# Four graph layers on eight cores: how stacked q and k reach their tiles, and where the V projections stand

## The chip, the cores and the metric

One Trainium2 chip, all 8 cores, each with one element of the batch and no exchange between them. The metric is the device time of the slowest core in microseconds. The runs before gave a median of 597.62 us.

## What is computed

Four layers follow one another on x (1024 rows x 256) with one adjacency matrix (1024 x 1024) per core. Layers 0, 2 and 3 hold the attentions on which this case turns; the kernel calls them attention a = 0, 1, 2. Layer 1 is a single-head graph attention.

```python
# layer 0 (layers 2 and 3 alike, with an output projection, norms, and in layer 2 a feed-forward part)
Q = (x @ W_q + b_q).reshape(B, N, 8, 32)
K = (x @ W_k + b_k).reshape(B, N, 8, 32)
V = (x @ W_v + b_v).reshape(B, N, 8, 32)
scores = einsum('bihd,bjhd->bhij', Q, K) / sqrt(32)
scores = scores + (a[:, :, None] + c[:, None, :] + b_g + log(adjacency + EPS))[:, None]
out = einsum('bhij,bjhd->bihd', softmax(scores), V) + x
```

## The kernel before

All engines run programs of their own, written out by hand, that meet at semaphores. SP issues every DMA, in order, and its waits hold up all that stands behind them in its queue.

**Projections.** q and k are made transposed: 8 pieces a layer, each of one `(g, m, h)` (head group of four heads, q or k, half of the 1024 columns), in the order of `QK` (L129 to L131). TensorE sums six f16 products (each float32 value is a high and a low f16 part, three terms, two chunks of 128) into one of the four banks of `bank_sc` (`pe_qk`, L468). ScalarE copies the high part into `parts`, VectorE the remainder (`dve_split_qk`, L568) and counts it in `v_lo`. V is made in four pieces of two row tiles each (`pe_v`, L476), 12 matmuls a piece, also in `bank_sc`; VectorE adds the bias row and writes `v_sb` (`dve_take_rows`, L578).

**Stacking.** The scores need, for each head, 32 rows of q high, q high, q low and k high, k low, k high on partitions 0 to 95 (`q_cat`, `k_cat`; `PART_ROWS`, L374). But a piece in `parts` has four heads on 128 partitions, in the order head, dimension. Class `Stacker` moves them: `out` (L386) waits for the split, stores both parts into the DRAM tensor `spill`, and `back` (L395) waits until the store has landed and loads three times 32 partitions x 4 heads. In layer 0 (L598 to L613) this is interleaved with the loads of adjacency tiles; in layers 2 and 3 `sp_stack_parts` (L405) does it: 6 stores and 18 loads.

**Attention.** 64 units, one per head and row tile of 128, eight of a group. Step s of TensorE (L804): turn the probabilities of unit s - 3 (two times four 128 x 128 transposes into the three banks of `bank_tr`, ordered by the ring `turn`), then the scores of unit s + 1 (two matmuls, L791), and from s = 11 on products with V of an earlier group (L828). The scores of unit u >= 2 wait until VectorE has taken unit u - 2's. VectorE (L1250): `biased` (L1193: scores plus the log adjacency tile, and the row's least value) and one half of the turned probabilities (L1247). ScalarE: exp (L1071) and the other half (L1038). The scores of unit 0 wait for the first group's `cat_in`, for the split of q/k piece 7 (L785) and for the last V piece (L786). TensorE's program calls `pe_v` whole just ahead of each `attention` (L920, L978, L1015). The pieces `(1, 0, 1)` (k, group 0, second half: piece 4 in layers 2 and 3, piece 2 in layer 0) must be stacked before unit 0. The regions `xT` and `parts` lie in the same memory as `pt`, where turned probabilities go.

Of the kernel before, what the change touches and what calls it, by code (L numbers as in the profile page):

```python
# [28 lines left out]
LAG = 3  # L29
PROBS = 4  # L30
# [71 lines left out]
def turn_ring():  # L102
# [3 lines left out]
    def attention(a):  # L106
        for s in range(LAST_STEP + 1):
# [34 lines left out]
def projections(ring, layer):  # L142
# [17 lines left out]
    for i in range(4):  # L160
        ring.add((layer, "v", i), "dve")
# [66 lines left out]
def graph_layers(nc, t):  # L228
# [42 lines left out]
    spill = nc.dram_tensor("spill", (2, 2, 2, P, N), F16, kind="Internal").ap()  # L271


# [44 lines left out]
    parts_out = [sem("q_parts_out"), sem("k_parts_out")]  # L318
# [58 lines left out]
    CAT_DMAS_FIRST = (6, 9)  # L377
    SBQ_DONE, KW_DONE, WG_DONE = 5, 5 + DC, 5 + 3 * DC

    class Stacker:  # L380


        def __init__(self, sp, layer, stacks):
            self.sp, self.layer, self.outs = sp, layer, [3 * stacks, 3 * stacks]
# [20 lines left out]
    def sp_stack_parts(sp, layer, stacks):  # L405

        both, stack = (0, 1), Stacker(sp, layer, stacks)
        stack.out(0, 0, (0,))
        stack.out(1, 0, (0,))
        stack.back(0, 0, (0,))  # L410
        stack.back(1, 0, (0,))
        stack.out(1, 0, (1,))
        stack.out(0, 0, (1,))
        stack.back(1, 0, (1,))
# [45 lines left out]

    def pe_rows_product(pe, ring, key, lhs, rhs, chunks=DC):

        out = pe_bank(pe, ring, key)
        for n in range(2):
            last = pe_accumulate(pe, out[:, n * D:(n + 1) * D], lambda s, c: lhs(n, s, c), rhs, chunks)
        last.then_inc(pe_dense, 1)
# [9 lines left out]
    def pe_v(pe, ring, a):  # L476

        for i in range(4):
            pe_rows_product(pe, ring, (STACK[a], "v", i),
                            lambda n, s, c: xT[:, s, c, (2 * i + n) * P:(2 * i + n + 1) * P],  # L480
                            lambda s, c: w_qkv[a][:, 2, s, c, :])
# [103 lines left out]
    with nc.allow_non_contiguous_dma(reason="packed vectors, once"), nc.Block() as block:  # L585
        @block.sync
        def _(sp):
# [10 lines left out]
            both, stack = (0, 1), Stacker(sp, 0, 0)  # L598
            stack.out(0, 0, (0,))
            stack.out(1, 0, (0,))  # L600
            stack.out(1, 0, (1,))
            stack.out(0, 0, (1,))
            sp_load_adj(sp, 0)
            stack.back(0, 0, (0,))
            stack.back(1, 0, both)
            sp_load_adj(sp, 1)
            stack.back(0, 0, (1,))
            for w in range(2):
                stack.out(w, 1, both)
            sp_load_adj(sp, 2)  # L610
            for w in range(2):
                stack.back(w, 1, both)
# [5 lines left out]
            for pair in range(1, 4 * PAIRS - 1):  # L618
# [11 lines left out]
                if pair == 2 * PAIRS:  # L630
                    sp_stack_parts(sp, 2, 1)
                if pair == 3 * PAIRS:
                    sp_stack_parts(sp, 3, 2)
# [921 lines left out]
```

## Time and profile before

| | |
|---|---|
| runs shown | 596.59, 597.62, 619.04 us |
| median | 597.62 us |
| profiled execution | 595.6 us |
| its span (slowest core) | 593.8 us |
| spans of the 8 cores | 588.3 to 593.8 us |
| TensorE, VectorE, ScalarE, GpSimd busy | 94%, 81%, 75%, 31% |
| starts of the scores of attentions 1, 2, 3 | 32.74, 242.30, 447.57 us |
| DMA: moved in all, HBM written | 43.62 MB, 7.34 MB |

The span is from the first to the last instruction of the core; the run's time has some 2 us around it. Busy shares are averages over stages with different limits, so a change in one stage is read from that stage's rows. TensorE's granted clock is given as a share of full speed: 1.00 is 2.4 GHz, 0.50 is 1.2 GHz.

### The profile page before, as it was taken

The numbers are of one execution on the slowest core, as the hardware profiler recorded it, in microseconds if no ns is written. First come the engines' busy times: TensorE is split into PE (matmuls) and PEld (weight loads), VectorE is DVE, ScalarE is ACT, GpSimd is POOL, SyncE is SP. The second block draws the span as 40 slices with busy tenths as digits, with TensorE's granted clock in tenths as the row PEclk, the third lists the DMA queues.
The fourth block names the chain that finished last, engine by engine and source line by source line (L and its number), as shares of the span: only waits on it lengthen the run. The fifth ranks groups of instructions, "written<-read, shape, count | busy, mean of one in ns | idle before, by whom it ended". The sixth has DMA issues, their size and how long they took to land.

```text
span 593.8 us, 11759 instructions; the slowest of 8 cores (588.3 to 593.8 us)
## 1 busy us (share of the span) xinstructions
PE 556.0 (94%) x4538; PEld 375.7 (63%) x4538; DVE 482.6 (81%) x900; ACT 447.4 (75%) x773; POOL 182.7 (31%) x136
## 2 busy tenths in 40 slices
PE   6988999999997998889999999899997899999994
PEld 4555666666676874566676666556865566667662
DVE  4689999999759977699989998573267998998986
ACT  4479999998735545599989898495156998998970
POOL 1022827262533417844445230220150030300001
PEclk8889999999999998799999999999997999999999
DMA  8895403030202324712020200200057020200002
GB/s 235 231 272 193 132 11 125 19 108 20 72 1 85 128 72 124 191 42 72 1 72 2 64 9 10 64 1 1 1 146 208 1 73 1 72 2 1 3 1 71
DMA packets 21222, 43.62 MB, mean 73 GB/s; under 512 B 2224, under 2 KB 9136, under 8 KB 20912
## 3 DMA queue, kind: packets, MB, share of 16 engines
q1 hardware_dynamic: 21168, 42.89, 24.7%
q8 instruction: 36, 0.59, 0.4%
q14 instruction: 18, 0.15, 0.1%
HBM read 35.54 MB, written 7.34 MB: 72 GB/s over the span
## 4 chain that ended last, share of the span: by engine, by line
PE 63%; DVE 12%; ACT 10%; issue 7%; DMA 5%; SPq 1%; POOL 1%; DVEq 0%; POOLq 0%; ACTq 0%
PE bank_tr L800 25%; PE bank_o L828 14%; PE bank_sc L791 11%; PE bank_sc L454 10%; ACT probs L1071 4%; DVE probs L1193 3%; DMA spill<-pt 2%; DVE pt L1247 2%; ACT pt L1038 2%; PE bank_tr L864 2%; DVE probs L1409 2%; DMA k_cat<-spill 1%; DMA pt<-in_x_cols 1%; ACT pt L499 1%; ACT pt L500 1%
## 5 line engine op out<-in xcount | busy, mean ns | idle before, releaser
L1193 DVE CUSTOM_DVE_ANT_0 probs<-bank_sc,ring_adj 128x1024 f32<-128x1024 f32 x192 | 232.7, 1215 | 6.0 <-PE bank_sc L791 6.0
L1071 ACT ACTIVATE probs<-probs,low_units 128x1024 f32<-128x1024 f32 x192 | 220.7, 1149 | 22.0 <-DVE low_units L1193 19.6
L800 PE MATMUL bank_tr<-ident,probs 128*128 128x128 f32 x1600 | 223.4, 280 | 8.3 <-ACT probs L1134 3.3
L800 PEld LDWEIGHTS bank_tr<-ident,probs 128*128 128x128 f32 x1600 | 183.7, 143 | 70.3 <-issue 32.2
L1247 DVE COPY pt<-bank_tr 128x512 f32<-128x512 f32 x192 | 132.0, 688 | 30.1 <-PE bank_tr L800 27.3
L1038 ACT ACTIVATE pt<-bank_tr 128x512 f32<-128x512 f32 x208 | 122.3, 592 | 23.9 <-PE bank_tr L800 22.9
L791 PE MATMUL bank_sc<-k_cat,q_cat 96*128 96x512 f16 x384 | 117.8, 390 | 10.7 <-DMA k_cat<-spill 6.3
L828 PE MATMUL bank_o<-pt,v_sb 128*32 128x256 f32 x1536 | 101.5, 385 | 1.7 <-ACT pt L1038 1.7
L828 PEld LDWEIGHTS bank_o<-pt,v_sb 128*32 128x32 f32 x1536 | 40.9, 109 | 54.2 <-issue 34.8
L791 PEld LDWEIGHTS bank_sc<-k_cat,q_cat 96*128 96x128 f16 x384 | 37.4, 100 | 19.0 <-DVE low_units L1193 7.4
L676 POOL TENSOR_SCALAR ring_adj<-ring_adj 128x1024 f32<-128x1024 f32 x8 | 22.0, 2766 | 69.8 <-DMA ring_adj<-in_adj 69.8
L709 POOL TENSOR_TENSOR small<-small,vec 128x4 f32<-128x4 f32 (+1 forms) x7 | 6.9, 979 | 117.3 <-DVE small L1295 117.3
L454 PE MATMUL bank_sc<-pt,w_qkv 128*128 128x512 f16 x144 | 36.4, 413 | 3.4 <-DVE w_qkv L1356 3.0
L1071 ACT ACTIVATION_READ_ACCUMULATOR probs<-probs,low_units 128x1 f32 x192 | 37.3, 194 | 0.0
L702 POOL TENSOR_TENSOR ring_adj<-ring_adj,col_row 128x1024 f32<-128x1024 f32 x8 | 19.0, 2374 | 49.9 <-ACT col_row L1030 49.8
L493 ACT ACTIVATE pt<-bank_sc,vec 128x512 f16<-128x512 f32 x24 | 16.4, 687 | 22.4 <-PE bank_sc L454 22.4
L426 POOL TENSOR_TENSOR ring_adj<-ring_adj,col_row 128x1024 f32<-128x1024 f32 x7 | 16.6, 2376 | 52.8 <-ACT ring_adj L1026 52.8
L726 POOL TENSOR_TENSOR x_sb<-x_sb,rows 128x512 f32<-128x512 f32 x12 | 15.8, 1341 | 44.5 <-PE bank_sc L440 36.2
L454 PEld LDWEIGHTS bank_sc<-pt,w_qkv 128*128 128x128 f16 x144 | 14.6, 104 | 23.3 <-issue 6.7
L551 DVE TENSOR_TENSOR pt<-pt 128x512 f16<-128x512 f32 x24 | 18.5, 777 | 13.0 <-ACT pt L500 12.9
L956 PE MATMUL bank_sc<-v_sb,pt 128*128 128x256 f32 x128 | 29.0, 379 | 0.0
L499 ACT ACTIVATE pt<-bank_sc,vec 128x512 f16<-128x512 f32 x24 | 17.5, 731 | 14.9 <-PE bank_sc L454 7.6
(111 smaller groups left out, 565.4 us busy)
## 6 DMA issues: line engine op xcount, KB each, us to landing
ring_adj<-in_adj SPq DMA_DIRECT2D x32, 512.0 KB, 5.2
staged<-in_w_late SPq DMA_DIRECT2D x15, 256.0 KB, 2.8
spill<-pt SPq DMA_DIRECT2D x12, 256.0 KB, 3.7
k_cat<-spill SPq DMA_DIRECT2D x12, 256.0 KB, 6.5
spill<-pt SPq DMA_DIRECT2D x6, 512.0 KB, 7.2
q_cat<-spill SPq DMA_DIRECT2D x18, 128.0 KB, 4.0
q_cat<-spill SPq DMA_DIRECT2D x9, 256.0 KB, 4.6
k_cat<-spill SPq DMA_DIRECT2D x12, 128.0 KB, 3.8
```

What stands on the lines that cost most here:

```text
L454: last = pe.matmul(out, lhs(l, c), rhs(r, c), start=(k == 0), stop=(k == len(steps) - 1))
L499: act.activation(hi, bank_sc[:, ring.bank(key), :], func, **kw)
L676: pool.tensor_scalar(tile, tile, ADJ_MIN, None, ALU.max).then_inc(p_clip, 1)
L702: pool.tensor_tensor(tile, tile, gate, ALU.add).then_inc(p_bias, 1)
L791: last = pe.matmul(bank_sc[:, 2 * (u % 2) + h2, :], q_cat[0:ROWS, h, tile * P:(tile + 1) * P], k_cat[0:ROWS, h, h2 * HALF:(h2 + 1) * HALF] ...
L800: last = pe.transpose(bank_tr[:, turn.bank((*key, i)), q * P:(q + 1) * P], src[:, (4 * i + q) * P:(4 * i + q + 1) * P], ident[:, :])
L828: last = pe.matmul(bank_o[32 * j:32 * j + 32, :], v_sb[:, m, h * HD:(h + 1) * HD], pt[:, group % 2, :, m, :].rearrange("p (n j) q -> p n j ...
L956: last = pe.matmul(bank_sc[:, gat_bank(n), 0:D], gat_pt[:, n % 2, m, :], v_sb[:, m, :], start=(m == 0), stop=(m == NT - 1))
L1038: act.activation(dst, bank_tr[:, turn.bank(key), :], ACT.Copy).then_inc(turn_free["act"], 1)
L1071: act.activation(probs[:, s % PROBS, :], probs[:, s % PROBS, :], ACT.Exp, scale=-1.0, bias=low_units[:, s % PROBS:s % PROBS + 1], accum_ou ...
L1193: dve.tensor_tensor_reduce(probs[:, u % PROBS, :], bank_sc[:, 2 * (u % 2):2 * (u % 2) + 2, :], ring_adj[:, tile % 4, :], -1.0, BIG, ALU.ad ...
L1247: dve.tensor_copy(dst, bank_tr[:, turn.bank(key), :].rearrange("p (m n) -> p m n", n=P)).then_inc(turn_free["dve"], 1)
```

## The change

The columns of the q and k weights (and their biases) are permuted on the host (`by_dim`) so that a piece has its 128 partitions in the order dimension, head. Then 128 source partitions read in order are just 32 partitions x 4 heads of the destination, and one DMA reads `parts` and writes `q_cat` or `k_cat` directly (`Stacker.move`): the tensor `spill`, its stores and the waits on them are gone. There are three DMAs a piece, as with the loads before; in layer 0 they stand in a new order among the adjacency loads.

The V projections leave the space ahead of the attention. They get keys in the ring `turn`, so banks of `bank_tr`, and stand in the attention: V piece 0 before the scores of unit 0, pieces 1, 2 and 3 behind the scores of units 1, 2 and 3. VectorE takes piece 0 before its first step and the others behind `biased` of steps 1, 2, 3. The scores of unit 0 no longer wait for V.

```diff
 def turn_ring():
     def attention(a):
+        for i in range(V_PIECES):
+            ring.add((a, "V", i), "dve")
...
 def projections(ring, layer):
...
-    for i in range(4):
-        ring.add((layer, "v", i), "dve")
...
-    CAT_DMAS_FIRST = (6, 9)
+    CAT_DMAS_FIRST = (9, 9)
...
-        def out(self, w, g, halves):
+        def move(self, w, g, halves):
             sp = self.sp
             sp.wait_ge(v_lo, max(dense.lo_done[self.layer, "qk", QK[self.layer].index((g, w, h))] for h in halves))
             n = slice(halves[0] * HALF, (halves[-1] + 1) * HALF)
-            sp.dma_start(spill[w, g][:, :, n].rearrange("s p n -> p s n"), parts[:, w, :, g, n]
-                         ).then_inc(parts_out[w], 16)
-            self.outs[w] += 1
-
-        def back(self, w, g, halves):
-            sp = self.sp
-            n = slice(halves[0] * HALF, (halves[-1] + 1) * HALF)
-            sp.wait_ge(parts_out[w], 16 * self.outs[w])
             for r, part in enumerate(PART_ROWS[w]):
-                sp.dma_start((q_cat, k_cat)[w][32 * r:32 * r + 32, HG * g:HG * g + HG, n],
-                             spill[w, g, part][:, n].rearrange("(j d) n -> d j n", j=HG)
+                sp.dma_start((q_cat, k_cat)[w][32 * r:32 * r + 32, HG * g:HG * g + HG, n], parts[:, w, part, g, n]
                              ).then_inc(cat_in[g if (w, halves) != (0, (1,)) else 1], 16)
...
+    def sp_stack_parts(sp, layer):
+        both, stack = (0, 1), Stacker(sp, layer)
+        stack.move(0, 0, (0,))
+        stack.move(1, 0, (0,))
+        stack.move(1, 0, (1,))
+        stack.move(0, 0, (1,))
         for w in range(2):
-            stack.back(w, 1, both)
+            stack.move(w, 1, both)
...
+    def pe_v(pe, a, i):
+        key = (a, "V", i)
+        turn.wait_free(pe, key, turn_free)
+        pe_two_tiles(pe, bank_tr[:, turn.bank(key), :], lambda n, s, c: xT[:, s, c, (2 * i + n) * P:(2 * i + n + 1) * P],
+                     lambda s, c: w_qkv[a][:, 2, s, c, :], DC).then_inc(pe_turn, 1)
...
# SP, layer 0
-            stack.out(0, 0, (0,))
-            stack.out(1, 0, (0,))
-            stack.out(1, 0, (1,))
-            stack.out(0, 0, (1,))
+            stack.move(0, 0, (0,))
+            stack.move(1, 0, (0,))
             sp_load_adj(sp, 0)
-            stack.back(0, 0, (0,))
-            stack.back(1, 0, both)
+            stack.move(1, 0, (1,))
             sp_load_adj(sp, 1)
-            stack.back(0, 0, (1,))
-            for w in range(2):
-                stack.out(w, 1, both)
+            stack.move(0, 0, (1,))
             sp_load_adj(sp, 2)
             for w in range(2):
-                stack.back(w, 1, both)
+                stack.move(w, 1, both)
             sp_load_adj(sp, 3)
...
# GpSimd, ahead of the split of the last layer's q/k/v weights
-                        pool.wait_ge(pe_dense, dense.filled((0, "v", 3)))
+                        pool.wait_ge(pe_turn, turn.filled((0, "V", V_PIECES - 1)))
...
# TensorE
                     pe.wait_ge(v_lo, dense.lo_done[STACK[a], "qk", 7])
-                    pe.wait_ge(dense_free["dve"], dense.nth[dense.index[(STACK[a], "v", 3)]])
...
             def attention(a, meanwhile):
+                pe_v(pe, a, 0)
                 scores(a, 0)
...
                         scores(a, s + 1)
+                    if s + 1 < V_PIECES:
+                        pe_v(pe, a, s + 1)
...
-            pe_v(pe, dense, 0)
...
# VectorE
+            def take_v(a, i):
+                key = (a, "V", i)
+                row = (first_rows[:, R_BV0:R_BV0 + 1], rows[:, R_BV1:R_BV1 + 1], rows[:, R_BV2:R_BV2 + 1])[a]
+                dve.wait_ge(pe_turn, turn.filled(key))
+                dve.tensor_tensor(v_sb[:, 2 * i:2 * i + 2, :],
+                                  bank_tr[:, turn.bank(key), :].rearrange("p (n d) -> p n d", n=2),
+                                  row.to_broadcast([P, 2, D]), ALU.add).then_inc(turn_free["dve"], 1)
+
             def attention(a, meanwhile):
+                take_v(a, 0)
                 for s in range(LAST_STEP + 1):
                     if s < UNITS:
                         biased(a, s)
+                    if 0 < s < V_PIECES:
+                        take_v(a, s)
...
-            for i in range(2):
-                dve_take_rows(dve, dense, (0, "v", i), i, first_rows[:, R_BV0:R_BV0 + 1])
             soul_bias(0)
-            for i in range(2, 4):
-                dve_take_rows(dve, dense, (0, "v", i), i, first_rows[:, R_BV0:R_BV0 + 1])
...
+def by_dim(w):
+    return w.reshape(-1, DC, HG, HD).transpose(0, 1, 3, 2).reshape(-1, D)
```

The last lines of the four-piece V work of layers 2 and 3 go in the same way from TensorE's and VectorE's programs. The host applies `by_dim` to the q and k weights and biases before they are laid out.

## Rows read from the trace of the kernel before

**Rows 1.** The page, first part: busy us (share of the span) and instructions of each engine

```profile
PE 556.0 (94%) x4538; PEld 375.7 (63%) x4538; DVE 482.6 (81%) x900; ACT 447.4 (75%) x773; POOL 182.7 (31%) x136
```

**Rows 2.** Chain that ended last, starts of attentions 2, 3: start us, us, what

```profile
232.96 4.96 DMA spill<-pt
...
238.76 3.49 DMA k_cat<-spill
...
437.06 5.25 DMA spill<-pt
...
443.16 4.37 DMA k_cat<-spill
```

**Rows 3.** Timeline of TensorE: start us, us, engine, line, operation [idle before <-releaser]

```profile
25.39 6.48 PE L454 MATMUL bank_sc<-w_qkv,pt 128*128 128x256 f16 x48
32.74 1.21 PE L791 MATMUL bank_sc<-k_cat,q_cat 96*128 96x512 f16 x4 [0.88 <-DVE v_sb L581]
...
235.14 5.40 PE L454 MATMUL bank_sc<-w_qkv,pt 128*128 128x256 f16 x48
242.30 1.04 PE L791 MATMUL bank_sc<-k_cat,q_cat 96*128 96x512 f16 x4 [1.76 <-DMA k_cat<-spill]
...
439.19 5.40 PE L454 MATMUL bank_sc<-w_qkv,pt 128*128 128x256 f16 x48
447.57 1.04 PE L791 MATMUL bank_sc<-k_cat,q_cat 96*128 96x512 f16 x4 [2.98 <-DMA k_cat<-spill]
```

**Rows 4.** Timeline of VectorE around the starts of the three attentions

```profile
26.32 0.75 DVE L574 SCALAR_TENSOR_TENSOR pt<-bank_sc,vec,pt 128x512 f16<-128x512 f32 x1 [0.83 <-ACT pt L493]
...
28.75 0.69 DVE L581 TENSOR_TENSOR v_sb<-bank_sc,pt 128x512 f32<-128x512 f32 x1 [0.88 <-PE bank_sc L454]
29.36 1.28 DVE L1348 SCALAR_TENSOR_TENSOR ring_adj<-ring_adj,small,col_row 128x1024 f32<-128x1024 f32 x1
...
33.58 1.23 DVE L1193 CUSTOM_DVE_ANT_0 probs<-bank_sc,ring_adj 128x1024 f32<-128x1024 f32 x1 [0.98 <-PE bank_sc L791]
...
41.21 1.21 DVE L1193 CUSTOM_DVE_ANT_0 probs<-bank_sc,ring_adj 128x1024 f32<-128x1024 f32 x1
...
236.06 0.75 DVE L574 SCALAR_TENSOR_TENSOR pt<-bank_sc,vec,pt 128x512 f16<-128x512 f32 x1 [0.55 <-ACT pt L493]
...
243.04 1.23 DVE L1193 CUSTOM_DVE_ANT_0 probs<-bank_sc,ring_adj 128x1024 f32<-128x1024 f32 x1 [1.77 <-PE bank_sc L791]
...
251.43 1.21 DVE L1193 CUSTOM_DVE_ANT_0 probs<-bank_sc,ring_adj 128x1024 f32<-128x1024 f32 x1
...
254.91 1.21 DVE L1193 CUSTOM_DVE_ANT_0 probs<-bank_sc,ring_adj 128x1024 f32<-128x1024 f32 x1
...
256.05 0.69 DVE L1247 COPY pt<-bank_tr 128x512 f32<-128x512 f32 x1
...
440.11 0.75 DVE L574 SCALAR_TENSOR_TENSOR pt<-bank_sc,vec,pt 128x512 f16<-128x512 f32 x1 [0.54 <-ACT pt L493]
...
448.22 1.23 DVE L1193 CUSTOM_DVE_ANT_0 probs<-bank_sc,ring_adj 128x1024 f32<-128x1024 f32 x1 [2.90 <-PE bank_sc L791]
...
456.45 1.21 DVE L1193 CUSTOM_DVE_ANT_0 probs<-bank_sc,ring_adj 128x1024 f32<-128x1024 f32 x1
```

**Rows 5.** All that touches k_cat: time of its loads from issue to landing

```profile
DMA to landing us min/median/max: 2.6/5.2/7.8
```

**Rows 6.** Timelines of ScalarE and SP (first attention), and of GpSimd (second)

```profile
26.19 1.14 ACT L1026 ACTIVATE ring_adj<-ring_adj,vec 128x1024 f32<-128x1024 f32 x1
31.78 1.15 ACT L1026 ACTIVATE ring_adj<-ring_adj,vec 128x1024 f32<-128x1024 f32 x1 [4.45 <-DMA ring_adj<-in_adj]
...
13.95 3.85 SPq L391 DMA_DIRECT2D spill<-pt  x4
...
238.91 2.35 POOL L702 TENSOR_TENSOR ring_adj<-ring_adj,col_row 128x1024 f32<-128x1024 f32 x1
```

**Rows 7.** Windows: us, busy of PE, PEld, DVE, ACT, POOL, then PEclk, DMA share, GB/s

```profile
244.00:250.60 6.60, 6.16 (x23) 4.19 (x24) 5.71 (x11) 5.86 (x11) 6.44 (x5) 0.50 0.72 233
```

More of the change, by code:

```diff
@@ L29 @@
 LAG = 3
+V_PIECES = NT // 2
 PROBS = 4
@@ L268, in graph_layers @@
     o_T = staged[:, LATE_SLOTS - 1, :].rearrange("p (c n) -> p c n", c=DC)
-    spill = nc.dram_tensor("spill", (2, 2, 2, P, N), F16, kind="Internal").ap()
     flat = pt[:, :, :, :, :].rearrange("p a b c d -> p (a b c d)")
@@ L376, in graph_layers, with __init__ @@
     STACK_DMAS = 9
-    CAT_DMAS_FIRST = (6, 9)
+    CAT_DMAS_FIRST = (9, 9)
     SBQ_DONE, KW_DONE, WG_DONE = 5, 5 + DC, 5 + 3 * DC
     class Stacker:
-        def __init__(self, sp, layer, stacks):
-            self.sp, self.layer, self.outs = sp, layer, [3 * stacks, 3 * stacks]
-        def out(self, w, g, halves):
+        def __init__(self, sp, layer):
+            self.sp, self.layer = sp, layer
+        def move(self, w, g, halves):
             sp = self.sp
@@ L459, in pe_product, with pe_two_tiles, pe_rows_product @@
         pe_accumulate(pe, pe_bank(pe, ring, key), lhs, rhs, chunks).then_inc(pe_dense, 1)
-    def pe_rows_product(pe, ring, key, lhs, rhs, chunks=DC):
-        out = pe_bank(pe, ring, key)
+    def pe_two_tiles(pe, out, lhs, rhs, chunks):
         for n in range(2):
             last = pe_accumulate(pe, out[:, n * D:(n + 1) * D], lambda s, c: lhs(n, s, c), rhs, chunks)
-        last.then_inc(pe_dense, 1)
+        return last
+    def pe_rows_product(pe, ring, key, lhs, rhs, chunks=DC):
+        pe_two_tiles(pe, pe_bank(pe, ring, key), lhs, rhs, chunks).then_inc(pe_dense, 1)
     def pe_qk(pe, ring, a, pieces):
@@ L474, in pe_qk @@
                        lambda s, c: xT[:, s, c, h * HALF:(h + 1) * HALF])
[L476 to L481, printed above, removed]
+    def pe_v(pe, a, i):
[3 more added lines that the diff above has]
+                     lambda s, c: w_qkv[a][:, 2, s, c, :], DC).then_inc(pe_turn, 1)
     def act_evacuate(act, ring, key, dst, func=ACT.Copy, **kw):
@@ L597, in _ @@
             sp.dma_start(x_sb[:, :, :], t["x_rows"]).then_inc(x_in, 16)
[L598 to L602, printed above, removed]
+            both, stack = (0, 1), Stacker(sp, 0)
+            stack.move(0, 0, (0,))
+            stack.move(1, 0, (0,))
             sp_load_adj(sp, 0)
-            stack.back(0, 0, (0,))
-            stack.back(1, 0, both)
+            stack.move(1, 0, (1,))
             sp_load_adj(sp, 1)
-            stack.back(0, 0, (1,))
-            for w in range(2):
-                stack.out(w, 1, both)
+            stack.move(0, 0, (1,))
             sp_load_adj(sp, 2)
             for w in range(2):
-                stack.back(w, 1, both)
+                stack.move(w, 1, both)
             sp_load_adj(sp, 3)
@@ L630, in _ @@
                 if pair == 2 * PAIRS:
-                    sp_stack_parts(sp, 2, 1)
+                    sp_stack_parts(sp, 2)
                 if pair == 3 * PAIRS:
-                    sp_stack_parts(sp, 3, 2)
+                    sp_stack_parts(sp, 3)
             for start, end in ((0, 4), (4, 6), (6, NT)):
@@ L977, in _ @@
             pe_qk(pe, dense, 1, range(4, 8))
-            pe_v(pe, dense, 1)
             def up(pieces):
@@ L1454, in _ @@
             dve_split_qk(dve, dense, 1, range(X_HALF_AT[2], 8))
-            for i in range(4):
-                dve_take_rows(dve, dense, (2, "v", i), i, rows[:, R_BV1:R_BV1 + 1])
             dve.wait_ge(v_normed, NT)
@@ L1496, in _ @@
             dve_split_qk(dve, dense, 2, range(2, 8))
-            for i in range(4):
-                dve_take_rows(dve, dense, (3, "v", i), i, rows[:, R_BV2:R_BV2 + 1])
             def scale_first():
@@ L1530 @@
     a = {name: np.asarray(value) for name, value in inputs.items()}
-    qkv = [[chunked(a[f"L0_gnn_W_{n}"]) for n in "qkv"], [chunked(a[f"L2_gnn_W{n}"]) for n in "qkv"],
-           [chunked(a[f"L3_gnn_W{n}"].T) for n in "qkv"]]
+    of_layer = [[a[f"L0_gnn_W_{n}"] for n in "qkv"], [a[f"L2_gnn_W{n}"] for n in "qkv"],
+                [a[f"L3_gnn_W{n}"].T for n in "qkv"]]
+    qkv = [[chunked(by_dim(w_q)), chunked(by_dim(w_k)), chunked(w_v)] for w_q, w_k, w_v in of_layer]
     late = {"fc": chunked(a["L1_gnn_fc_w"].T), "qkv1": np.stack(qkv[1], 1), "up": chunked(a["L2_gnn_Wf1"]),
             "down": chunked(a["L2_gnn_Wf2"]), "qkv2": np.stack(qkv[2], 1)}
-    vectors = [a[source].reshape(-1)[-n * P:] for _, source, n in COL_SOURCES if n > 1]
+    vectors = [(by_dim(a[source]) if name[:2] in ("bq", "bk") else a[source]).reshape(-1)[-n * P:]
+               for name, source, n in COL_SOURCES if n > 1]
     scalars = [np.broadcast_to(a[source].reshape(1, 1), (P, 1)) for _, source, n in COL_SOURCES if n == 1]
```

6 lines of the change are left out of this document (removed).

## The prediction

> **What bounds the kernel now.** I read the page's busy shares first: TensorE is busy 94% of the span, VectorE 81%, ScalarE 75% [rows 1]. That says that TensorE sets the pace, but it is an average over an attention's steady part, where its products fill it, and its start, where they don't. So I next read the chain that ended last around the three places where an attention starts (u = 0 of `scores`), as there the change works. In the second attention (a = 1) the chain is a run of two transfers: at 232.96 SP issues the store of the k half `(w, g, h) = (1, 0, 1)` into DRAM, it lands 4.96 us later, SP issues three loads back, the last at 238.76, and it lands after 3.49 us [rows 2]. In the third (a = 2) the same pair takes 5.25 and 4.37 us, from 437.06 on [rows 2]. Then TensorE's timeline: its V products (48 matmuls, 5.40 us) stand ahead of the scores and end long before, and it sits idle 1.76 and 2.98 us for `k_cat` [rows 3]. So the V products there cost nothing: they hide in the transfer. In the first attention it is otherwise: the V products (6.48 us, at a lower clock) run until 31.9, and the scores start at 32.74, 0.88 us after, released by the last V rows that VectorE copies [rows 3]. No transfer binds there.
>
> Last, VectorE's timeline at these starts, because the first units of an attention are paced by it: a `biased` step takes it 1.14 us (254.91 to 256.05) and a copy of a 128x512 tile from PSUM 0.61 (28.75 to 29.36), 1.75 a unit [rows 4], while TensorE has gaps. From unit 12 on the products with V join and TensorE is the bound again, so what shifts the first twelve units shifts the rest.
>
> **The transfer, attentions 2 and 3.** Removed: the store, its landing, and SP's wait on it (6 stores and as many waits per attention). What stays is three DMAs per piece of q or k with the same destination rows, now read from `parts`. SP meets the k half at the same time as before, since its wait is the same `v_lo`; ahead of it on SP stand six moves instead of a mix of stores and loads, and they are issued by the time piece 4 is split. The last of the three is issued 0.85 us after the first can go (238.76 less 237.91) [rows 2]. Its landing time from inside SBUF is not in this trace. Bounds from the nearest rows: loads into `k_cat` land after 2.6 us at least and 7.8 at most [rows 5]. I take the value of the very same destination at the same place, 3.49 and 4.37, as only the source differs. So the k half is there at 232.96 + 0.85 + 3.49 = 237.3 instead of 242.3, and at 437.06 + 0.86 + 4.37 = 442.3 instead of 447.6.
>
> Is anything else later than that? `scores(a, 0)` now follows one V piece (5.40 / 4 = 1.35 us) after the q and k products: 235.14 + 1.35 = 236.5, and 439.19 + 1.35 = 440.5 [rows 3]. It also waits for the split of the last q/k piece, which VectorE ends at 236.06 + 0.75 = 236.8 and 440.11 + 0.75 = 440.9 [rows 4]. Both are earlier, by 0.5 us and 1.4. So the transfer still ends last, and the start moves by 5.0 us in attention 2 and 5.3 in attention 3. In attention 2, tile 17 of the adjacency is ready at 238.91 + 2.35 = 241.3 [rows 6]; unit 4 needs it at about 245, 3.7 us of cover.
>
> The Trainium skill ("DMA: Bandwidth & Descriptors", on the anatomy of one DMA) puts a transfer at about 2.0 us plus its bytes over 436 GB/s, most of the 2 us being the receipt from the target memory, HBM the heaviest. By it an estimate for 384 KB would be 2.9 us, and the split of the last piece would then end last; this is the second rival's result. The 4.96 and 3.49 us here lie above it.
>
> **The first attention.** The scores no longer wait for four V pieces. VectorE's order becomes: splits until 26.32 + 0.75 = 27.07, then the bias of tile 0, then V piece 0, then `biased(0)`. The bias needs ScalarE's logarithm, which ends at 26.19 + 1.14 = 27.33 [rows 6], and takes 1.28; V piece 0 takes 0.61 [rows 4]. So `biased(0)` starts at 27.35 + 1.28 + 0.61 = 29.25 instead of 33.58: 4.3 us. TensorE has V piece 0 and the scores done by 25.5 + 1.6 + 0.6 = 27.7 [rows 3]. SP had met the four splits of group 0 by 13.95 + 3.85 = 17.8 [rows 6]; it issues the moves of the k halves by about 18, and even at the 7.8 us of the slowest load [rows 5] they are there by 26, before 27.1. The second tile's logarithm waited 4.45 us for its adjacency load [rows 6]; that load now stands behind no wait for a store.
>
> **What the V pieces cost in their new place.** Three pieces now stand between the first scores, on TensorE 3 x 1.35 us, on VectorE 3 x 0.61 = 1.83 us. VectorE is what paces these units, so its share counts, less the gaps that it had there. From `biased(0)` to `biased(5)` it now has five steps, three V copies and two probability copies: 5 x 1.14 + 5 x 0.61 = 8.75 us. Before it took 251.43 - 243.04 = 8.39, 456.45 - 448.22 = 8.23, and 41.21 - 33.58 = 7.63 [rows 4]. The loss is 0.4, 0.5 and 1.1 us. TensorE fits under it if its clock stays up: two scores 0.9, V1, scores 2, V2, scores 3, V3 and the turning of unit 0 end 6.7 us after the start, VectorE's third V copy at 7.1. In the first attention V pieces take 1.6 and `scores(2)` waits for the bias, so I add 0.4: 1.5 in all. Before, part of the gap was TensorE's clock: it stood at 0.50 of full speed from 244 to 250.6 [rows 7], after the idle stretch. In the new order TensorE idles for 0.8 us in attention 2 and 1.8 in attention 3, and then has V pieces to work on, so I take it as staying at 2.4 GHz.
>
> **Sum.** First attention 4.3 - 1.5 = 2.8; second 5.0 - 0.4 = 4.6; third 5.3 - 0.5 = 4.8; together 12.2 us. The other parts cost nothing: the permutation of weights is on the host, the PSUM banks of the V pieces are the three of the turning ring, free at that point, and a bank of it is waited for only behind VectorE's own copies, counted above. GpSimd's wait at the late weights moves with V3 and falls in a stretch where it idles. The profiled execution took 595.6 us (span 593.8), so the sum gives 583.4 for such a one. The median of the runs shown is 2.0 us higher, 597.6, so the time to expect is 585.4; I write 585.
>
> **Rivals.**
> *A: as summed*, 585, own range 583.5 to 587. Chance 0.45.
> *B: the move inside SBUF lands sooner*, as it reads SBUF where the load read DRAM and no stores share the engines. At the row's lowest, 2.6 us, it lands at 236.4 and 440.5, and the split of piece 7 decides instead: 0.5 and 1.4 us more, 583. For it: the stores beside the loads are gone. Against it: the destination rows and their 1 KB runs are the same. Chance 0.25.
> *C: the clock falls and the V pieces run at 1.2 GHz.* At half speed for 6.6 us TensorE does 3.3 us less, of which 0.4 lie under VectorE: 2.9 us an attention. One attention gives 588, all three 594; I name 590. For it: the idle 1.8 us in attention 3 is as long as the 1.76 after which the clock fell in attention 2 [rows 3, 7]. Against it: there a second gap of 0.99 us followed, which V1 now fills. Chance 0.2.
> *D: a transfer from SBUF to SBUF is slow*, if reading and writing SBUF hinder each other. Two starts each lose what it exceeds 3.9 us by: time = 585 + 2 (t - 3.9). It undoes the gain at t = 10.2 us for the last of three DMAs, and makes the kernel slower by over 2% at 16. The store (a read of SBUF) took 5 and the load (a write) 3.5, so even both one after the other, 8.5 us, gives 594. Chance 0.08 that it lands between 6 and 10 (589 to 597), 0.02 that it is beyond and slower than before: 600 and over.
>
> **How the numbers follow.** The likeliest is A, 585. The range takes in A, B and most of C: 582 to 591. It is faster by over 2% (about what a measurement of this kernel can tell from no change) below 585.7: all of B, 0.25, and about 0.3 of A's 0.45, as its centre lies at 2.04%: 0.55. Slower by over 2% only at D's far end: 0.02. The rest, 0.43, is within 2%.
>
> **What would show it.** No DMA named `spill`; the wait of TensorE for `k_cat` gone or under 1 us in attention 2 and under 2 in attention 3; scores of attention 2 starting 5 us plus the first attention's 2.8 earlier, near 234.5, and of attention 3 near 434.9; the V matmuls in four groups of 12 between scores; `biased(0)` to `biased(5)` 8.8 us; a granted clock of 1.00 in the first ten us of attentions 2 and 3. A clock of 0.50 there says C. A landing over 5 us says D. If the starts moved as said and the end did not, a later wait took it, and the steady part would show a new gap on TensorE.

## The result, and the profile after

The changed kernel takes 586.94 us (median of 4 runs, 585.15 to 589.13), the one before 598.0 (median of 4, 619.04 left out of the ratio): ratio 0.9832 [0.9801, 0.9862], so it is faster, by somewhat less than 2%. The forecast was 585 with a range of 582 to 591. By these medians 11.1 us are gained, where the sum had said 12.2. The profiled execution took 586.06 us where before it was 595.6, 9.5 us less, and the span of its slowest core is 584.0 for 593.8. In some executions of any kernel here some cores show a lower granted clock and the time is longer; ratios leave these out.

The page of the changed kernel, busy us (share of the span) and instructions of each engine, which answers [rows 1]; then the moves, with their size and the median us from issue to landing:

```profile
PE 548.4 (94%) x4538; PEld 372.9 (64%) x4538; DVE 481.7 (82%) x900; ACT 448.5 (77%) x773; POOL 183.2 (31%) x136
...
q_cat<-pt SPq DMA_DIRECT2D x18, 128.0 KB, 3.8
k_cat<-pt SPq DMA_DIRECT2D x18, 128.0 KB, 3.8
q_cat<-pt SPq DMA_DIRECT2D x9, 256.0 KB, 8.9
k_cat<-pt SPq DMA_DIRECT2D x9, 256.0 KB, 11.7
```

The counts of instructions stand as they were and the shares within two points, so the shares say nothing of the change. The second block does: no `spill` is left, the 128 KB moves land in 3.8 us, and the 256 KB ones take 8.9 and 11.7 us, more than any load into `k_cat` took before [rows 5]. The chain of work that ended last, at the starts of attentions 2 and 3 (start us, us, what), answers [rows 2]:

```profile
231.79 0.76 DVE pt L558
232.56 0.55 SPq L389
233.11 0.04 issue
233.15 0.61 SPq L389
233.76 0.04 issue
233.80 3.54 DMA k_cat<-pt
237.34 0.05 issue
237.38 0.62 PE bank_sc L769 x2
238.02 1.23 DVE probs L1171
...
440.39 11.49 DMA k_cat<-pt
451.88 0.05 issue
451.92 0.62 PE bank_sc L769 x2
```

In attention 2 one transfer stands where two stood: the split ends, SP issues three moves, the last at 233.80, and it lands 3.54 us later. In attention 3 the chain goes past the start and hangs on something that the forecast did not have: one k move of 256 KB that takes 11.49 us, for which a product of unit 8 waits. TensorE's timeline shows both places, and where the V products now stand (last in a line: idle before it and who ended it), to be held against [rows 3]:

```profile
234.75 1.47 PE L435 MATMUL bank_tr<-w_qkv,pt 128*128 128x256 f16 x12
237.38 1.04 PE L769 MATMUL bank_sc<-k_cat,q_cat 96*128 96x512 f16 x4 [1.16 <-DMA k_cat<-pt]
238.25 1.48 PE L435 MATMUL bank_tr<-w_qkv,pt 128*128 128x256 f16 x12
239.57 0.60 PE L769 MATMUL bank_sc<-k_cat,q_cat 96*128 96x512 f16 x2
...
251.76 0.61 PE L769 MATMUL bank_sc<-k_cat,q_cat 96*128 96x512 f16 x2 [1.32 <-DMA k_cat<-pt]
...
437.09 1.04 PE L769 MATMUL bank_sc<-k_cat,q_cat 96*128 96x512 f16 x4 [1.12 <-DMA k_cat<-pt]
...
451.92 0.61 PE L769 MATMUL bank_sc<-k_cat,q_cat 96*128 96x512 f16 x2 [1.78 <-DMA k_cat<-pt]
```

The V products come in groups of 12 matmuls at 1.47 us between scores. The first scores wait 1.16 and 1.12 us, the new waits of 1.32 and 1.78 us are at unit 8. VectorE's timeline around both starts, for [rows 4]:

```profile
235.67 0.75 DVE L558 SCALAR_TENSOR_TENSOR pt<-bank_sc,vec,pt 128x512 f16<-128x512 f32 x1 [0.54 <-ACT pt L477]
...
238.02 1.23 DVE L1171 CUSTOM_DVE_ANT_0 probs<-bank_sc,ring_adj 128x1024 f32<-128x1024 f32 x1 [1.00 <-PE bank_sc L769]
...
246.74 1.22 DVE L1171 CUSTOM_DVE_ANT_0 probs<-bank_sc,ring_adj 128x1024 f32<-128x1024 f32 x1
...
435.42 0.75 DVE L558 SCALAR_TENSOR_TENSOR pt<-bank_sc,vec,pt 128x512 f16<-128x512 f32 x1 [0.54 <-ACT pt L477]
...
437.74 1.23 DVE L1171 CUSTOM_DVE_ANT_0 probs<-bank_sc,ring_adj 128x1024 f32<-128x1024 f32 x1 [0.97 <-PE bank_sc L769]
```

`biased(0)` to `biased(5)` is 238.02 to 246.74, 8.72 us: five steps and five copies without a gap, as summed (8.75). The windows of the same core (us, busy of the five engines, PEclk, DMA share, GB/s) for [rows 7]:

```profile
434.00:440.00 6.00, 4.88 (x37) 3.30 (x35) 4.36 (x6) 3.67 (x5) 0.94 (x1) 1.00 1.05 153
440.00:446.00 6.00, 5.89 (x48) 4.72 (x47) 6.00 (x13) 4.88 (x11) 0.00 (x0) 1.00 1.06 130
446.00:452.00 6.00, 3.85 (x28) 2.73 (x27) 5.77 (x10) 5.97 (x10) 0.00 (x0) 1.00 0.74 92
```

The granted clock is 1.00 (2.4 GHz) in these windows, and the DMA engines are full for twelve microseconds at only 130 to 153 GB/s (a share a little over 1 is how the profile shows full engines).

**Over all eight cores.** I read the same marks on every core, from VectorE's timelines, and took medians. The wait is from the end of the last q/k split to `biased(0)`; the others are the time from `biased(0)` to a later `biased`:

| us, median of 8 cores | wait 2 | wait 3 | 0 to 5, a = 1 / 2 | 0 to 8 | 0 to 12 | 0 to 60 |
|---|---|---|---|---|---|---|
| before | 5.90 | 5.84 | 7.68 / 7.15 | 12.99 / 12.68 | 19.48 / 19.17 | 116.63 / 116.34 |
| after | 1.65 | 1.61 | 8.72 / 8.72 | 14.43 / 14.71 | 20.88 / 21.16 | 117.65 / 117.93 |

So an attention's start gains 4.2 us in both, and the rest gives back 1.0 and 1.6. In attention 1 `biased(0)` moves from 32.30 to 29.14, `biased(60)` from 149.95 to 147.00, and the last q/k split of attention 2 comes 2.9 us earlier (237.18 to 234.25). Together 2.9 + 3.2 + 2.6 = 8.7 us, of the 9.25 by which the median core's span fell (592.30 to 583.05).

The medians hide one thing. The clock is 1.00 at the starts of attentions 2 and 3 on all eight cores, where in the kernel before it fell to 0.50 there on seven and on four. But it falls behind the new wait at unit 8 on some cores: 4 and 6 in attention 1, 3 in attention 2, 7 in attention 3. Core 4, the slowest, in attention 1, a line of TensorE and a window:

```profile
44.08 0.60 PE L769 MATMUL bank_sc<-k_cat,q_cat 96*128 96x512 f16 x2 [1.89 <-DMA k_cat<-pt]
46.00:48.00 2.00, 2.00 (x11) 1.74 (x10) 1.73 (x3) 1.89 (x4) 1.35 (x2) 0.50 0.99 380
```

These cores need some 1 us more to unit 60 than the others of the same attention (116.83 and 117.20 for 115.57 to 115.96; 118.75 for 117.59 to 117.90; 118.87 for 117.89 to 118.05).

### The profile page after: what moved, and what is told of

Its sections match the earlier page's. It is cut to its first block, busy times and chain, and to the rows that moved or that the text cites. A ratio compares the mean times of both kernels' runs of the same rounds, so it can differ in the third digit from the quotient of the medians.

```text
span 584.0 us, 11746 instructions; the slowest of 8 cores (580.7 to 584.0 us)
## 1 busy us (share of the span) xinstructions
PE 548.4 (94%) x4538; PEld 372.9 (64%) x4538; DVE 481.7 (82%) x900; ACT 448.5 (77%) x773; POOL 183.2 (31%) x136
## 4 chain that ended last, share of the span: by engine, by line
PE 63%; DVE 12%; ACT 8%; issue 7%; DMA 6%; SPq 2%; POOL 1%; POOLq 0%; DVEq 0%; ACTq 0%
PE bank_tr L778 25%; PE bank_o L809 15%; PE bank_sc L769 10%; PE bank_sc L435 10%; DMA k_cat<-pt 5%; ACT probs L1049 3%; DVE probs L1171 2%; DVE pt L1225 2%; PE bank_tr L845 2%; DVE probs L1395 2%; SPq L389 2%; DMA pt<-in_x_cols 1%; ACT pt L483 1%; ACT pt L1016 1%; ACT pt L484 1%
## 5 line engine op out<-in xcount | busy, mean ns | idle before, releaser
L778 PE MATMUL bank_tr<-ident,probs 128*128 128x128 f32 x1600 | 219.2, 277 | 7.3 <-ACT probs L1112 3.3
L778 PEld LDWEIGHTS bank_tr<-ident,probs 128*128 128x128 f32 x1600 | 180.7, 141 | 66.7 <-issue 33.3
L769 PE MATMUL bank_sc<-k_cat,q_cat 96*128 96x512 f16 x384 | 115.1, 382 | 8.5 <-DMA k_cat<-pt 7.3
L936 PE MATMUL bank_sc<-v_sb,pt 128*128 128x256 f32 x128 | 30.3, 392 | 0.0
## 6 DMA issues: line engine op xcount, KB each, us to landing
k_cat<-pt SPq DMA_DIRECT2D x9, 256.0 KB, 11.7
```

The costliest lines, as they stand in the source:

```text
L769: last = pe.matmul(bank_sc[:, 2 * (u % 2) + h2, :], q_cat[0:ROWS, h, tile * P:(tile + 1) * P], k_cat[0:ROWS, h, h2 * HALF:(h2 + 1) * HALF] ...
L778: last = pe.transpose(bank_tr[:, turn.bank((*key, i)), q * P:(q + 1) * P], src[:, (4 * i + q) * P:(4 * i + q + 1) * P], ident[:, :])
L936: last = pe.matmul(bank_sc[:, gat_bank(n), 0:D], gat_pt[:, n % 2, m, :], v_sb[:, m, :], start=(m == 0), stop=(m == NT - 1))
```

## Experiments

My theory after this reading: the gain is the store and its landing, and it counts only because the V products have left the front; what is lost is VectorE's and TensorE's work in the first units, and a wait at unit 8 for slow moves. The rivals: one half of the change makes the gain alone; the clock; the issue of DMAs on SP; the copies of V alone.

**The moves alone**, the V products left where they were, four pieces ahead of the scores.

```diff
-        stack.out(1, 0, (0,))
...
-        stack.back(1, 0, (0,))
...
+        stack.move(1, 0, (0,))
```

> One part alone: the direct moves, with all four V pieces ahead of the scores as before. Theory (the two parts need each other): in attentions 2 and 3 the transfer now ends before the V pieces, so the start is set by the last V copy of VectorE, about 1.0 us earlier than before in attention 2 and 2.2 in attention 3, and in attention 1 nothing changes. About 3 us in all: ratio to the kernel before 0.995. Rival (the transfer alone carries the gain): starts 4.5 to 5 us earlier each, ratio 0.985.

594.09 us, ratio 0.9940 [0.9917, 0.9963]. TensorE's timeline, attention 2:

```profile
237.29 5.40 PE L435 MATMUL bank_sc<-w_qkv,pt 128*128 128x256 f16 x48
243.57 1.02 PE L770 MATMUL bank_sc<-k_cat,q_cat 96*128 96x512 f16 x4 [0.88 <-DVE v_sb L565]
```

The first scores no longer wait for the transfer: they are released by the last V rows, on all eight cores in attentions 2 and 3. The V products, free before because they lay in the transfer, are now the wall. The time is as expected, the parts less so: the start comes 0.6 us earlier in both in the median (5.33 and 5.24 us from the last split to `biased(0)`, for 5.90 and 5.84), where 1.0 and 2.2 were expected, read from the slowest core. With no V piece between them, TensorE's gap of 0.88 us and the next of 0.99 or 0.90 were followed by a clock of 0.50 at 9 of these 16 starts, which costs this kernel a part of its gain: these cores take 116.4 to 117.5 us to unit 60, the others 115.9.

**The V pieces alone**, store and load kept.

```diff
+                pe_v(pe, a, 0)
...
+                    if s + 1 < V_PIECES:
+                        pe_v(pe, a, s + 1)
...
-            pe_v(pe, dense, 0)
```

> The other part alone: V pieces between the first scores, transfers over DRAM as before. Theory: attention 1 starts 3 us earlier; the starts of 2 and 3 still wait for the same transfer and gain nothing, while VectorE has three V copies more in the first units, 1.8 us each, so 3.0 - 3.6 = 0.6 us slower or no change, ratio 1.00. If TensorE's clock falls in the idle stretch with V pieces behind it, up to 3 us slower for each of the two: ratio 1.01. Rival (moving V pays by itself in every attention): ratio 0.99.

602.69 us, ratio 1.0065 [1.0029, 1.0101]. TensorE's timeline on core 0:

```profile
237.08 1.47 PE L455 MATMUL bank_tr<-w_qkv,pt 128*128 128x256 f16 x12
243.82 1.89 PE L794 MATMUL bank_sc<-k_cat,q_cat 96*128 96x512 f16 x4 [5.27 <-DMA k_cat<-spill]
245.50 2.77 PE L455 MATMUL bank_tr<-w_qkv,pt 128*128 128x256 f16 x12
```

The window 244 to 246 us of that core shows the granted clock:

```profile
244.00:246.00 2.00, 2.00 (x7) 0.82 (x6) 1.10 (x1) 0.00 (x0) 2.00 (x2) 0.50 0.58 155
```

With nothing to do for 5.27 us, TensorE comes back at 0.50 (1.2 GHz), and a V piece takes 2.77 us for 1.47. `biased(0)` to `biased(5)` is 10.5 us in the median where the changed kernel has 8.72. This is rival C, seen where the wait is long: the clock is 0.50 at 15 of the 16 starts of attentions 2 and 3. Alone the halves give 0.9940 and 1.0065, a product of 1.000; together 0.983. Each makes the other worth something.

**The same with TensorE kept at work in the wait**, on the V-alone kernel: extra matmuls on `ident` ahead of the scores.

```diff
+                if a:
+                    keep_warm(42)
```

> v_only with 42 matmuls of no use (128x128 float32, 0.117 us each, 4.9 us) on TensorE in attentions 2 and 3, between V piece 0 and the scores of unit 0, in the stretch in which it idles 5 to 7 us for the transfer. Theory (the first units of v_only are slow since TensorE's clock falls in that stretch and V pieces then run at 1.2 GHz): biased(0) to biased(5) falls from 10.5 to 8.72 us in attentions 2 and 3, 3.6 us in all, ratio from 1.0065 to 1.000. Rival (they are slow from the V copies or from DMA traffic): 10.5 us stays and the ratio too.

This gives no time. In the profiled execution six cores have a granted clock of 0.81 in attention 1 and the layer behind it, until 200 us, and spans of some 620 us where cores 4 and 5 have 602 and 598; in the others two to six cores are 20 us or more behind the rest, so 634.55 us can't be compared. The extra work was also mis-sized, as TensorE's timeline on core 4 shows:

```profile
238.84 9.54 PE L882 MATMUL bank_o<-ident 128*128 128x128 f32 x84
248.22 1.03 PE L794 MATMUL bank_sc<-k_cat,q_cat 96*128 96x512 f16 x4
249.09 1.48 PE L455 MATMUL bank_tr<-w_qkv,pt 128*128 128x256 f16 x12
```

42 calls are 84 passes and 9.54 us, twice my figure. What it does show: with no idle time ahead, the V piece takes 1.48 us, and all eight cores, at a clock of 1.00 by then, have 8.72 us from `biased(0)` to `biased(5)` in both attentions against 10.5 without the extra work. The V copies are the same, so they are not the cause of the 1.8 us; the clock is the likely one. But more than the clock was changed: the start also comes some 4 us later after the last split (9.65 us), when more of the transfers are over, so DMA traffic is not ruled out.

**Source in DRAM.** In attentions 2 and 3 the moves read a fixed DRAM tensor, with the same destinations, sizes and order.

```diff
+                src = fixed[:, n] if self.layer else parts[:, w, part, g, n]
```

> In layers 2 and 3 the moves read a fixed DRAM tensor of the same shape in place of the split parts; waits, destinations, sizes and order stay (so q and k of these layers are not the real ones). Theory (a source in SBUF is what makes the moves slow): SP's issue returns from 0.61 to about 0.43 us, the 256 KB DMAs land in 4 to 6 us and not 8 to 12, TensorE's wait at unit 8 goes in attentions 2 and 3, the starts come 0.5 us sooner: span about 2 us under the changed kernel's 583. Rival (the bytes and their 32-partition destinations are the limit whatever the source): landing 8 to 12 us and the wait at unit 8 as in the changed kernel.

586.93 us (2 runs), ratio 0.9818 [0.9769, 0.9867], which the times don't set apart from the changed kernel. In the profiled execution cores 1, 3 and 5 have spans of 583.8 to 584.6 us and the other five 579.4 to 580.6; why these three are late is open. The trace does set it apart. The page, DMA issues:

```profile
q_cat<-fixed SPq DMA_DIRECT2D x12, 128.0 KB, 3.9
k_cat<-fixed SPq DMA_DIRECT2D x12, 128.0 KB, 3.5
q_cat<-fixed SPq DMA_DIRECT2D x6, 256.0 KB, 6.6
k_cat<-fixed SPq DMA_DIRECT2D x6, 256.0 KB, 8.6
```

and a window of core 5, attention 3, in which only moves are under way:

```profile
442.00:444.00 2.00, 2.00 (x19) 1.61 (x18) 2.00 (x4) 1.50 (x3) 0.00 (x0) 1.00 1.06 254
```

The like window of the changed kernel, 440 to 446 us above, has 130 GB/s at the same share of 1.06. With the DRAM source the windows of core 5 around this one show 247 GB/s at 0.99 and 205 at 0.94. The Trainium skill ("SBUF — State Buffer", Door 1, the DMA port swizzle) has 32 partitions reach 8 of 16 ports; half of the 436 GB/s that it gives is an estimate of 218. The DRAM source runs near it and in two of these windows above it; the estimate is for one move, and here several are under way at once, so the measurement decides. Reading from SBUF gives some half of that, so this bound is not the one that held there. The 256 KB moves take 6.6 and 8.6 us rather than 8.9 and 11.7, and `biased(0)` to `biased(8)` is 13.94 in both attentions, where it was 14.43 and 14.71: the wait at unit 8 is the slow moves. The 128 KB moves, which gate the start, land in the same 3.5 to 3.9 us; the start comes 0.1 and 0.4 us earlier after the last split in the median (1.52 and 1.20 for 1.65 and 1.61), on cores 1, 3 and 5 later in attention 2 (2.09 to 2.21).

Two things missed. The 256 KB moves were expected to land in 4 to 6 us, so the rival, which holds their bytes and 32-partition destinations to be the limit whatever the source, is half right. And the SBUF source was thought to make SP's issue slow (0.61 us for one, where a load took 0.42 before, half of 238.76 less 237.91 [rows 2]). The issue stays at 0.58 to 0.60 with a DRAM source, so the source is not the reason. Which property of the access is stays open.

**The order of the moves.** Those that unit 8 needs go ahead of the second half of q, with a third semaphore for the latter, waited for before unit 6's turning.

```diff
         stack.move(1, 0, (1,))
+        stack.move(0, 1, (0,))
+        stack.move(1, 1, (0,))
+        stack.move(1, 1, (1,))
         stack.move(0, 0, (1,))
-        for w in range(2):
-            stack.move(w, 1, both)
+        stack.move(0, 1, (1,))
```

> The changed kernel with the moves that unit 8 needs ahead of those that only units 32 and 40 need, these waited for ahead of turning unit 6. Theory (the wait at unit 8 is a queue in the DMA engines, and it costs 0.5 to 0.8 us an attention on the path): biased(0) to biased(8) 13.95 us in all three, in place of 14.3 to 14.7, 1.5 us in all: ratio 0.981. Rival (the steady part absorbs the wait anyway): same time as the changed kernel, 0.983.

> The reordered kernel once more beside pool_bias: 0.9785, with biased(0) to biased(8) 13.95 us in all attentions; 0.002 above pool_bias by act_v's measure, the same as pool_bias if ScalarE's copies were worth nothing.

584.9 us, ratio 0.9785 [0.9753, 0.9817], and again 584.2, 0.9763 [0.9728, 0.9797]. `biased(0)` to `biased(8)` is 13.94 in every attention, as with the DRAM source. At unit 60 it is 117.61 and 117.60, where the changed kernel had 117.65 and 117.93: the wait that shows 0.5 to 0.8 us at unit 8 is worth 0.04 and 0.33 by unit 60, as the units behind it take it up: from `biased(12)` to `biased(20)` the changed kernel needs 16.44 us and this one 16.83. So most of the 1.0 to 1.6 us that the first units cost isn't this wait. On single cores it was worth more: in the profiled executions of both runs of this order the clock is not at 0.50 behind unit 8 on any core in any attention, and no core loses the 1 us. The slowest core's span lies 1.7 and 1.1 us above the median core's (means over the runs), where it is 2.3 in the changed kernel and 3.5 in the one before. By time alone the new order isn't shown to be faster: the intervals overlap.

**The changed kernel once more**, beside the next two.

> The changed kernel once more, unchanged, beside the next two: ratio to the kernel before 0.983. If the gain of the new order of moves (0.9785 in another call) was chance, this one comes to 0.979 as well; by the steps it should stay 0.003 to 0.004 above it, with biased(0) to biased(8) 14.3 to 14.7 us in attentions 2 and 3.

585.95 us, 0.9811 [0.9783, 0.9839]. This time the wait at unit 8 shows in the median in attention 3 alone (13.95 and 14.66 us to unit 8). Behind it the clock falls to 0.50 on cores 3 and 7 there, and on core 6 in attention 1.

**Two V pieces ahead of the scores** in attentions 2 and 3, in the time of the transfer.

```diff
+AHEAD = (1, 2, 2)
...
-                pe_v(pe, a, 0)
+                for i in range(AHEAD[a]):
+                    pe_v(pe, a, i)
...
-                take_v(a, 0)
+                for i in range(AHEAD[a]):
+                    take_v(a, i)
```

> The reordered kernel with V pieces 0 and 1 both ahead of the scores of unit 0 in attentions 2 and 3. TensorE idles 1.1 us there for the transfer and VectorE 1.0 us. Theory (the V copies cost the path what VectorE has no gap for): the start comes 0.2 us later, biased(0) to biased(5) falls by one copy from 8.72 to 8.12, so 0.4 us a start, 0.8 us in all: ratio 0.977. Rival (the copies are covered by the wait for TensorE): 8.7 stays and the time rises by 0.4 us.

585.29 us, 0.9794 [0.9758, 0.983]: no gain. In attention 2 it does what was expected: `biased(5)` comes after 8.20 us, and the start 0.2 us later. In attention 3 two things eat the gain. The start comes 1.1 us later after the last split (2.70 us in the median for 1.58), on core 4 as the k move lands after 4.70 us rather than 3.47; why is open. And `biased(5)` comes after 8.2 us on five cores but 9.8 on three. Core 4 is one of these, TensorE's timeline:

```profile
434.49 1.04 PE L773 MATMUL bank_sc<-k_cat,q_cat 96*128 96x512 f16 x4 [1.02 <-DMA k_cat<-pt]
436.42 0.61 PE L773 MATMUL bank_sc<-k_cat,q_cat 96*128 96x512 f16 x2 [0.90 <-DVE low_units L1179]
436.86 2.46 PE L437 MATMUL bank_tr<-w_qkv,pt 128*128 128x256 f16 x12
```

and its window:

```profile
438.00:440.00 2.00, 2.00 (x10) 1.06 (x8) 1.29 (x3) 1.93 (x4) 0.00 (x0) 0.50 1.15 158
```

A second gap of 0.90 us follows the first of 1.02, where the changed kernel has a V piece, and the clock falls to 0.50. The forecast's argument against rival C was that V1 fills this gap. It does, and where it doesn't, C can come true, but need not: cores 2 and 7 have the same two gaps here, 1.31 and 1.21 us and then 0.90, and keep 1.00. Counted over the starts of attentions 2 and 3, the clock fell at 9 of 16 with the moves alone, where all have both gaps, and here at 3 of the 5 that have both; with V1 in the gap it fell at none, in the profiled executions of the changed kernel, its repeat, and both runs of the reordered one, 16 starts each. That V1 keeps the clock up is what these counts speak for; no run changes V1 alone.

**V pieces 1 to 3 copied by ScalarE**, on the reordered kernel.

```diff
+                    if 0 < s < V_PIECES:
...
+                        act.activation(v_sb[:, 2 * s:2 * s + 2, :].rearrange("p n d -> p (n d)"),
+                                       bank_tr[:, turn.bank(key), :], ACT.Copy).then_inc(turn_free["act"], 1)
...
-                    if 0 < s < V_PIECES:
-                        take_v(a, s)
```

> The reordered kernel with V pieces 1 to 3 copied by ScalarE (a plain copy, so the V bias of these six row tiles is left out) and not by VectorE. Theory (the three copies on VectorE are the whole price of V's new place, 1.8 us an attention): biased(0) to biased(5) falls from 8.72 to about 7.6, as ScalarE takes over part of the pace, 1 us an attention: ratio 0.974. Rival (TensorE's V products are the price, so the engine that copies does not matter): 8.7 and no change, 0.9785.

583.12 us, 0.9762 [0.9734, 0.9791]. `biased(5)` moved from 8.72 to 8.46 only (8.20 in attention 1), where 7.6 was expected. This kernel leaves out the V bias of six row tiles. VectorE's timeline on core 4:

```profile
240.54 1.23 DVE L1182 CUSTOM_DVE_ANT_0 probs<-bank_sc,ring_adj 128x1024 f32<-128x1024 f32 x1 [0.40 <-PE bank_sc L772]
...
242.73 0.69 DVE L1236 COPY pt<-bank_tr 128x512 f32<-128x512 f32 x1 [0.95 <-PE bank_tr L781]
```

With its copies gone VectorE waits 0.40 and 0.95 us for TensorE, which has three V pieces between the scores (1.31 us from the start of one to the scores behind it). The two engines cost nearly the same here; taking the work from one bares the other. The interval overlaps those of the reordered kernel, so this gain too is read from the trace: 117.34 us to unit 60 for 117.60.

**The whole of it:** ScalarE copies, GpSimd adds the bias, in place, before the first product with V.

```diff
+                for i in range(1, V_PIECES):
+                    pool.wait_ge(turn_free["act"], turn.nth[turn.index[(a, "V", i)]])
+                    piece = v_sb[:, 2 * i:2 * i + 2, :]
+                    pool.tensor_tensor(piece, piece, row.to_broadcast([P, 2, D]), ALU.add).then_inc(p_v, 1)
```

> act_v made whole: the reordered kernel, V pieces 1 to 3 copied by ScalarE and their bias row added in place by GpSimd, which idles there; the products with V of row tiles 2 on wait for it. Theory (GpSimd's three additions of 1.25 us are hidden, as the first product that needs them is at step 14): as act_v, biased(0) to biased(5) 8.2 and 8.46 us, ratio 0.976. Rival (GpSimd is late, its additions hold the products or the adjacency tiles of unit 16 on): a wait of TensorE at step 14 or of VectorE at unit 16, ratio 0.979 or more.

582.81 us, 0.9744 [0.971, 0.9779], the lowest of all medians: 1.4 us under the reordered kernel's 584.2 beside it, and 3.1 and 4.1 us under the changed kernel's 585.95 and 586.94, measured at other times. GpSimd's timeline on core 7:

```profile
248.12 3.74 POOL L696 TENSOR_TENSOR v_sb<-v_sb,rows 128x512 f32<-128x512 f32 x3
```

The additions take 3.74 us of an engine that is idle for most of the span, and the time is that without them, 583.12, within the runs' scatter. The intervals of this kernel and the reordered one overlap, so its lead over that one (0.27 us an attention at unit 60, 117.34 against 117.61) is read from the trace.

## Why the prediction came out as it did

**The mechanism held.** Two transfers became one and it ends last at the start; V pieces run between scores at 2.4 GHz; `biased(0)` to `biased(5)` is 8.72 us for 8.75 in attentions 2 and 3; the last move lands after 3.54 us for the 3.49 taken. The time of 586.94 lies at the upper end of case A's own range, 583.5 to 587. The sum was somewhat too large: 12.2 us for 11.1 by the medians of the runs, and for 9.5 in the profiled pair. That pair can be taken apart in two ways, by the median of the cores and from slowest core to slowest core, which are two different ones, 5 before and 4 after (first units: at unit 60):

| us | forecast | median core | core 5 to core 4 |
|---|---|---|---|
| attention 1, at the last split of attention 2 | 4.3 - 1.5 = 2.8 | 2.9 | 0.4 |
| attention 2, start | 5.0 | 4.2 | 4.6 |
| attention 2, first units | -0.4 | -1.0 | -0.3 |
| attention 3, start | 5.3 | 4.2 | 5.8 |
| attention 3, first units | -0.5 | -1.6 | -0.9 |
| together | 12.2 | 8.7 | 9.6 |

From slowest to slowest the terms of attentions 2 and 3 came out near the forecast, together 9.2 us for 9.4, and the miss is "First attention 4.3 - 1.5 = 2.8". On core 4 `biased(0)` came at 29.80, not 29.25, and from there to unit 60 it took 116.83 us where core 5 had taken 114.49, a loss of 2.3 us for 1.5; some 1.3 of it is the wait at unit 8 with the fallen clock behind it (115.57 on cores 5 and 7, which had neither). Another 1 us or so went by the last split of attention 2, on two different cores and for no cause that the runs show. So the scores of attention 2 start at 237.38 and those of attention 3 at 437.09, where the forecast had named 234.5 and 434.9, and TensorE's wait in attention 2 is 1.16 us, not under 1.

On the median core the misses are others, and they say where the figures of one core don't hold for the rest.

**The first units: "Before it took 251.43 - 243.04 = 8.39, 456.45 - 448.22 = 8.23".** The 8.39 and 8.23 are of the slowest core; no other core took so long in either attention (the others 6.93 to 7.78). Another core of the kernel before, 6, VectorE's timeline in attention 3:

```profile
443.85 1.22 DVE L1193 CUSTOM_DVE_ANT_0 probs<-bank_sc,ring_adj 128x1024 f32<-128x1024 f32 x1 [0.78 <-PE bank_sc L791]
...
450.78 1.22 DVE L1193 CUSTOM_DVE_ANT_0 probs<-bank_sc,ring_adj 128x1024 f32<-128x1024 f32 x1
```

and its window:

```profile
443.00:451.00 8.00, 5.71 (x34) 3.43 (x35) 7.22 (x14) 5.88 (x11) 0.00 (x0) 1.00 0.89 267
```

6.93 us, which is 5 x 1.14 + 2 x 0.61 = 6.92 with no gap, at a clock of 1.00. There were no gaps to set against the V copies on such a core, and they cost their whole 1.8 us to `biased(5)`; to unit 60 this core took 115.89 us, where the changed kernel takes 117.89 and more in this attention and the reordered one 117.60. The gaps that the forecast credited came with the fallen clock [rows 7], which other cores had too (seven of the eight in attention 2, four at the start of attention 3), but with less lost by unit 5. To unit 12 the slowest core had taken 20.10 and 19.95; the reordered kernel, free of the new wait, takes 20.44 on all, so the loss of this core would be 0.3 and 0.5, the forecast's figures. The step was right for the core it was read from; the median core had taken 19.48 and 19.17.

**The starts: "so the start moves by 5.0 us in attention 2 and 5.3 in attention 3".** The same cause, and smaller ones. From the last split to `biased(0)` the slowest core took 6.23 and 7.36 us, the median 5.90 and 5.84: 0.3 and 1.5 us of the gain were that core's alone. "Issued 0.85 us after the first can go" failed as well: the three moves take SP 0.60 us each, so the last goes 233.80 - 232.56 = 1.24 us after the first, 0.4 more. Against that, in attention 3 the last move did not take the 4.37 us assumed but 3.44 to 3.60, and the time from the last split to `biased(0)` is 1.61 us, as in attention 2.

**A wait that the forecast did not have.** It asked what is late next only at unit 0. The moves for unit 8 stand last in SP's queue behind all others, and at 130 GB/s an attention's twelve moves of 128 KB and six of 256 KB, 3.1 MB, need 24 us of full engines. It showed as up to 1.78 us on TensorE in attentions 2 and 3 and 2.10 in attention 1. In the median it was worth 0.04 and 0.33 us by unit 60 (the forecast had "what shifts the first twelve units shifts the rest"; of the 0.44 us at unit 12 in attention 2 there are 0.05 left at unit 20), but on the cores whose clock fell behind it some 1 us, and one of them is the slowest.

**Attention 1** came out at 2.9 for 2.8 in the median by luck, with both of its terms off: the start moved 3.2 us, as the slowest core's 33.58 was the latest of the eight (median 32.30), and the 1.2 us lost to unit 5 (7.71 to 8.90) were won back by unit 8, as the kernel before had waits of its own there (15.03 us to unit 8, after it 14.32).

**The rivals.** B did not happen: the move lands in 3.44 to 3.69 us at the starts, about the load's 3.49 and not its 2.6, and above the estimate of 2.9 too. C did not happen in this kernel at either start, but it did at unit 8 on some cores, and at the start in three variants. D is half true: moving inside SBUF is slow by rate, not by landing time of a small piece, and it hits the queue's end and not the start. D's "time = 585 + 2 (t - 3.9)" put the harm at the wrong place.

## What to carry to other kernels

A cost that lies in another's shadow and the shadow itself should be priced as a pair: here each half alone changed the time by -0.6% and +0.65%, both together by -1.7%. Read the stretch on every core before a gain is summed: a change can make another core the slowest, as here, and the terms read from one core then add up to the gain of none. What counts for the metric is also how far the slowest core lies from the rest: over the runs the median core's span fell by some 10 us and the slowest's by 11 to 12. Where filler work stands between short waits, look at the clock before it is pulled forward: here that freed 0.5 us and cost three cores 1.6.

## What the runs showed of the hardware

- Moves from SBUF to SBUF with 32 destination partitions keep the DMA engines full at 130 GB/s; the same destinations from DRAM reach 205 to 254 in the windows of core 5. The 256 KB moves take 8.9 and 11.7 us in the median, from DRAM 6.6 and 8.6. What in the read of SBUF makes it slow wasn't tried.
- SP spends 0.60 us to issue such a move, from SBUF or DRAM, where a load of the old form took 0.42. Three in a row delay the last by 1.24 us.
- Two short gaps of TensorE, 0.88 to 1.31 and 0.90 to 0.99 us, with one group of scores between them, were followed by a clock of 0.50 at some starts and not at others (9 of 16 with the moves alone, 3 of 5 with two V pieces ahead in attention 3). A gap of 1.07 to 1.29 us with a V piece behind it was followed by it at none of 16. The wait at unit 8 was followed by it where it was 1.59 to 2.10 us, but not each time: after 1.78 us on core 4 in attention 3 the clock stayed at 1.00.
